# A fused recurrent layer: which slots of the scan loop take VectorE's background operations with two operands in SBUF

### What is the reference?

```python
xn = layernorm(x)                                   # x: 16 x 2048 x 1024, f32
# s: 16 heads of 64 channels, 48 states each
u  = rmsnorm(xn); uc = causal_conv4(u) @ pw_w.T + pw_b; xh = heads(uc)
dt_x, B, C = split(xh @ x_proj_w.T)
dt = softplus(dt_x @ dt_proj_w.T + dt_proj_b)
def step(h, t):                                     # over the 2048 positions
    h = exp(dt_t * A) * h + (dt_t * u_t) * B_t      # state: 64 x 48 per head
    return h, sum_s(h * C_t)
x1 = xn + y @ out_proj_w.T + out_proj_b
h2 = rmsnorm(x1)
s  = x1 + (silu(h2 @ gate_w.T) * (h2 @ up_w.T)) @ down_w.T
g  = silu(int8_linear(xn, weight) + bias)           # quantized per token / channel
return x + s * g
```

### What was edited?

`v_advance` loses its argument `locked`. The second value that the generators yield is still there and is no longer looked at.

```diff
-    def v_advance(st, j, locked):
+    def v_advance(st, j):
         while True:
             if st.due is None:
                 st.due = next(st.gen, (10 ** 9, False))
-            due, lock = st.due
-            if due > j or (lock and not locked):
+            if st.due[0] > j:
                 return
             st.due = None
...
         for J in range(NT_ALL):
-            v_advance(bg, min(J + 2, NT_ALL - 1), J % 3 == 1)
+            v_advance(bg, min(J + 2, NT_ALL - 1))
             if J % 3 == 1 and J // 3 + 1 < NT_ALL // 3:
                 v_w(v, J // 3 + 1)
             v_scan(v, J)
```

### What did one profiled run look like?

The page is one execution under the profiler, slowest core; times in us unless marked ns, Lnnn a source line. Parts: engine busy times, 40 slices in busy tenths (PEclk is TensorE's granted clock), DMA queues, the critical chain, the costliest instruction groups (busy, mean ns, idle before and its releaser), DMA issues.

```text
span 5473.0 us, 51815 instructions; the slowest of 8 cores (5416.8 to 5473.0 us)
## 1 busy us (share of the span) xinstructions
PE 3247.7 (59%) x10435; PEld 1197.2 (22%) x10640; DVE 4861.8 (89%) x2946; ACT 2810.0 (51%) x4280; POOL 3325.5 (61%) x1596
## 2 busy tenths in 40 slices
PE   3853564733564756557456475766766856733489
PEld 2311221300221312222122131222222312200133
DVE  3169999999999999999999999999999999999623
ACT  3545767745766644444576775445444444434211
POOL 3036767677767666666676766666666666677400
PEclk9975685955685978788668597777766778755678
DMA  7644657622444444444334344344443444421335
GB/s 89 137 129 90 106 139 93 146 56 60 83 119 73 125 110 104 119 106 108 91 79 123 75 126 108 106 119 113 106 111 104 114 110 104 111 53 48 89 129 166
DMA packets 299621, 571.55 MB, mean 104 GB/s; under 512 B 59504, under 2 KB 116720, under 8 KB 298672
## 3 DMA queue, kind: packets, MB, share of 16 engines
q1 hardware_dynamic: 298032, 551.43, 40.6%
q0 software_dynamic: 1280, 16.78, 2.8%
HBM read 502.31 MB, written 99.37 MB: 110 GB/s over the span
## 4 chain that ended last, share of the span: by engine, by line
DVE 46%; issue 22%; PE 13%; ACT 11%; DMA 4%; SPq 1%; POOL 1%; DVEq 1%; ACTq 0%; POOLq 0%
DVE hb L1770 36%; DVE wb L1752 6%; ACT pa L1418 5%; PE pg L803 4%; PE pa L941 1%; PE py L948 1%; PE pa L963 1%; ACT cy L1423 1%; DMA g_xsc<-nat 1%; POOL mb L1850 1%; DMA wst<-g_op 1%; PE pg L876 1%; PE pg L829 1%; DVE ba L1622 1%; PE pg L816 1%
## 5 line engine op out<-in xcount | busy, mean ns | idle before, releaser
L1850 POOL TENSOR_TENSOR mb<-hb,bcl 128x1024 bf16<-128x1024 f32 x1536 | 3264.9, 2126 | 1788.1 <-DVE wb L1752 1522.9
L1418 ACT ACTIVATE pa<-dtr,cols 128x1024 f32<-128x1024 f32 x1536 | 1713.5, 1116 | 1969.4 <-DVE hb L1770 1961.6
L1004 PE MATMUL py<-mb,sel 128*128 128x512 bf16 x3005 | 1186.7, 502 | 1447.1 <-POOL mb L1850 1367.6
L1770 DVE TENSOR_TENSOR_SCAN hb<-pa,cy,wb 128x1024 f32<-128x1024 f32 x768 | 1760.1, 2330 | 33.1 <-ACT pa L1418 28.9
L1770 DVE TENSOR_TENSOR_SCAN hb<-pa,wb 128x1024 f32<-128x1024 f32 x768 | 1709.2, 2268 | 42.7 <-ACT cy L1423 40.0
L1752 DVE TENSOR_TENSOR wb<-dur,bcl 128x3072 bf16<-128x3072 bf16 x512 | 931.5, 1819 | 12.2 <-DMA dur<-g_du 12.2
L1004 PEld LDWEIGHTS py<-mb,sel 128*128 128x128 bf16 x3072 | 274.8, 106 | 2287.3 <-issue 2206.6
L876 PE MATMUL pg<-ba,wst 128*128 128x512 bf16 x1501 | 459.3, 463 | 231.0 <-DVE fa L1615 161.8
L829 PE MATMUL pg<-ba,wst 128*128 128x512 bf16 x1250 | 324.4, 404 | 112.0 <-ACT fa L1309 101.8
L876 PEld LDWEIGHTS pg<-ba,wst 128*128 128x128 bf16 x1536 | 165.3, 113 | 517.7 <-issue 460.6
L889 PE MATMUL pg<-ba,wst 128*128 128x512 bf16 x752 | 226.9, 465 | 39.5 <-ACT fa L1354 37.2
(11 more groups left out here) (187 smaller groups left out, 2768.3 us busy)
## 6 DMA issues: line engine op xcount, KB each, us to landing
dtr<-g_dt SPq DMA_DIRECT2D x256, 512.0 KB
dur<-g_du SPq DMA_DIRECT2D x256, 256.0 KB
wst<-g_gu SPq DMA_DIRECT2D x128, 512.0 KB, 3.8
wst<-g_dn SPq DMA_DIRECT2D x64, 512.0 KB, 6.1
wst<-g_bcw SPq DMA_DIRECT2D x96, 256.0 KB, 4.0
fa<-x SPq DMA_DIRECT2D x32, 512.0 KB, 11.0
g_xn<-fa SPq DMA_DIRECT2D x32, 512.0 KB, 20.7
wst<-g_pw SPq DMA_DIRECT2D x64, 256.0 KB, 6.2
```

Of the source, the lines that this page charges most:

```text
L1004: i = t.matmul(out=sl(py, hf * 512, 512), lhsT=sl(sel, d8 * 128, 128), rhs=sl(mb, (J % 4) * TN + hf * 512, 512), start=first, stop=last, s ...
L1418: a.activation(out=sl(pa, (J % 2) * TN, TN), in_=sl(dtr, (dd % 3) * TN, TN), func=AF.Exp, scale=col(C_A + ti)).then_inc(s["exp"], 1)
L1770: v.tensor_tensor_scan(out=sl(hb, (J % 3) * TN, TN), data0=sl(pa, (J % 2) * TN, TN), data1=sl(wb, (g % 2) * 3072 + (j % 3) * TN, TN), init ...
L1850: g.tensor_tensor(out=sl(mb, (J % 4) * TN, TN), in0=sl(hb, (J % 3) * TN, TN), in1=sl(bcl, ((c % 2) * 12 + 6 + ti) * TN, TN), op=ALU.mult). ...
```

### How long did it take before?

| | |
|---|---|
| time, median of 3 runs | 5446.49 us (5435.32 to 5458.12) |
| the profiled execution's own time | 5474.69 us |
| its span, slowest core | 5473.0 us |
| VectorE busy | 4861.8 us, 89% |
| GpSimd busy | 3325.5 us, 61% |
| TensorE busy | 3247.7 us, 59% |
| ScalarE busy | 2810.0 us, 51% |

### Did it help?

| | before | after |
|---|---|---|
| time, median (4 runs each) | 5447.65 us | 5603.12 us |
| range of the runs | 5435.32 to 5458.12 us | 5583.26 to 5623.38 us |
| the profiled execution's own time | 5474.69 us | 5591.03 us |
| its span, slowest core | 5473.0 us | 5589.3 us |
| VectorE busy on that core | 4861.8 us | 4968.0 us |

The account below looks back on a forecast made before the run. VectorE was taken to bound the loop. Losses of 68 us in F, 34 in O and some 5 in P, against perhaps 10 won from freed buffers, gave about +97 us: 5543 us, range 5435 to 5635.

Parts of the forecast that it names:

- VectorE bounds the loop: From 420 to 5000 us VectorE is busy for 4466.6 of 4580 us, so at most 113 us could be won.
- One engine waits until the other's instruction ends: Where VectorE and GpSimd both read two operands from SBUF; a moved pair then loses up to one product.
- A moved pair in F loses one whole product: Two thirds of 48 pairs in F are moved, each partner waiting 2.1 us: 32 x 2.1 = 68 us.
- The partner waits for a semaphore, and the product slips into that gap: In a moved pair, the first operation gets in behind the scan; its partner then waits 2.1 us with VectorE idle.
- the triples in O run on without a gap: Triples in O are mostly independent and may run on; half of 32 moved are charged, 34 us.
- The preparation in P: The preparation in P, moved into any slot, adds some 5 us.
- Earlier operations free buffers: Operations that run earlier free buffers earlier, worth perhaps 10 us of the idle time.
- The way named for the other side: VectorE always gets in first, GpSimd's product is delayed under the next scan at no cost; time about 5415 us.

### Why was the prediction right in its mechanism and in direction, and where its terms were off?

The change let VectorE's background operations with two SBUF operands run in all three slots of a group, where before they had waited for the one slot in which GpSimd stands idle. The kernel went from 5447.65 to 5603.12 us, +155 us; 5543 us (+97) had been predicted, with a range of 5435 to 5635. On dies with a granted clock above 0.74 in both it went from 5434 to 5564 us, +129 us. **The main cause:** in the slots without the w product VectorE's operation is held by GpSimd's product of 2.1 us, and VectorE bounds the loop. The instructions of VectorE, the same 2946, were busy 106.2 us longer (4861.8 to 4968.0 us). With the real operations replaced, in the very same slots, by reductions of equal length that are not held (their additions and products are left out), the kernel took 5463.5 us without the gate and 5453.3 us with it; at a granted clock above 0.74, 5450.0 and 5429.2 us. So the order alone costs some 20 us and the holds the rest. With the real operations in any slot but only one to a slot, the kernel took 5465.1 us, against 5479.3 us of the kernel before on that chip (ratio 0.999, 0.9949 to 1.0031).

- *VectorE bounds the loop, and at most 113 us of idle time could be won.* Right: none was won; each held microsecond came out in the span (106.2 of 116.3 us between the slowest cores of the two profiled executions).
- *One engine waits until the other's instruction ends, VectorE standing idle.* Right in the wait: the held multiplication in F has a median of 2425 ns against 692 alone, and ends 0.55 us behind the end of the product. The profile shows the hold as busy time of the instruction, not as idle time.
- *A moved pair in F loses one whole product, 2.1 us; 32 of them, 68 us.* Mis-sized: 53.9 us (48.6 in the multiplication, 5.3 in the addition). 30 pairs stood in slots without w, and each paid once. The usual hold is 1.73 us (2425 less 692 ns), as the product had started before the multiplication was issued. Two pairs paid 2.6 us in their addition instead, the first behind the scan: GpSimd was late by another job of 0.55 us, and the end of one product and the whole of the next ran ahead of it. With only these pairs let into any slot the multiplications were held exactly as much (92.9 us busy in both), and the kernel took 55 us more by medians, 57 at a granted clock above 0.74.
- *The partner waits for a semaphore, and the product slips into that gap; the triples in O run on without a gap, so half of 32 is charged, 34 us.* This is the step that failed. The gap isn't needed: the addition of a triple depends on nothing of the operation ahead of it, starts 0.64 us behind it while it still runs, and was held up to 2.62 us. 37 groups stood in slots without w, and 26 of them paid once: 22 in the addition and 4 in the multiplication. The three lines of the triples grew by 48.6 us (42.5, 6.7 and -0.6).
- *The preparation in P, 5 us.* 3.0 us.
- *Earlier operations free buffers and win 10 us.* Wrong in sign: VectorE was idle 10.1 us longer on the slowest core and 19 us on cores 0 to 3, above all because the addition in O reached its wait for the load of xT sooner (25.9 us against 14.1 on the slowest core). With the reductions in their place, the kernel without the gate was again the slower one, by 21 us at a granted clock above 0.74.

The terms as measured add to 106.1 us of holds and 10.1 of idle time, 116 us, on the slowest cores, and to 109 and 19, 128 us, on cores 0 to 3. What the medians show beyond that, up to 155 us, goes, as far as the runs tell, with the granted clock and not with the change: two of the four runs of the kernel after had a die or both at 0.70 to 0.71. The nearness of +97 owes something to luck: F was charged 14 us too much and O 15 us too little. The miss against 128 us is in the term of the freed buffers, -10 where +19 was measured. The way named for the other side, in which VectorE always gets in first, is what the kernel with one operation per slot does; it gave back the loss, and some 6 us at a granted clock above 0.74 (5429.1 against 5435.0) of the 30 us of gain that had been put to it.

### What carries over to other kernels?

Where GpSimd works on SBUF beside VectorE, count how many VectorE operations that collide with it stand one behind the other in a slot. The first behind an event that both engines wait for got in ahead of GpSimd's product in 28 of 30 pairs here. Each product can then hold one of the rest until it ends, whether there is a gap between them or not. Either put them where GpSimd is idle for a reason of its own (the gate of the kernel before), or spread them one to a slot: the two took the same time here within 6 us. Read the mean duration of a group and its median and maximum beside its minimum (for the multiplication in F a mean of 1452, a median of 2425 and a minimum of 691 ns), as a held instruction is shown as busy and not as waiting.

### What was not expected of the hardware?

An operation on a single SBUF operand was held like one with two: the copy with a factor, f32 to bf16 with an input step of two elements, took 427 ns for 512 elements unheld and 2158 ns on the median. So "one operand" is no test of safety. In these runs the pace told them apart: what ran at 0.40 to 0.45 us for 512 elements was held, and what ran at 0.65 to 0.69 us with one SBUF operand (the reduction, and the operations with their other operand in PSUM) was not. And GpSimd's product gets in even between two VectorE instructions that overlap at their edges.
